# The Mamba scan of a two-layer decoder: state sums and dt*u*B made by TensorE in 64x64 tiles

**Profile.** How to read it: one execution, slowest core, us unless ns; L and a number is a source line. 1 busy time by engine, 2 the same in 40 slices (tenths; PEclk the granted TensorE clock), 3 DMA queues, 4 the chain that set the end, 5 groups by cost and what they waited for, 6 DMA issues and landing times. The chain is left out here.

```text
span 877.7 us, 14518 instructions
## 1 busy us (share of the span) xinstructions
PE 722.6 (82%) x4318; PEld 530.6 (60%) x4321; DVE 695.3 (79%) x1515; ACT 550.1 (63%) x1383; POOL 515.2 (59%) x545
## 2 busy tenths in 40 slices
PE   5899999999999886299999149869899999961465
PEld 3588888888888774198897024345455555641333
DVE  6777788888898874877787456796999999769957
ACT  2545555555565553276676766688998788209286
POOL 2067777777777863255553572437999899624211
PEclk9999999999999999599999559979999999995679
DMA  8735000000000500058857330032322223010001
GB/s 318 240 145 240 1 1 1 8 1 7 8 1 7 206 7 13 19 165 214 237 164 124 90 102 19 3 119 70 99 97 96 87 92 110 0 49 0 0 13 36
DMA packets 30171, 70.52 MB, mean 80 GB/s; under 512 B 5456, under 2 KB 19472, under 8 KB 28176
## 3 DMA queue, kind: packets, MB, share of 16 engines
q1 hardware_dynamic: 25536, 57.15, 18.5%
q0 software_dynamic: 4560, 12.46, 6.6%
HBM read 59.17 MB, written 10.42 MB: 79 GB/s over the span
## 5 line engine op out<-in xcount | busy, mean ns | idle before, releaser
L1911 POOL TENSOR_TENSOR arena<-arena 128x1024 f32<-128x1024 f32 x63 | 148.5, 2387 | 38.6 <-DVE arena L1834 23.4
L1834 DVE TENSOR_TENSOR_SCAN arena<-arena,ps 128x1024 f32<-128x1024 f32 x64 | 143.9, 2277 | 15.1 <-PE ps L1536 8.0
L1557 PE MATMUL ps<-arena 128*128 128x512 f32 x256 | 120.1, 592 | 0.0
L648 PE MATMUL ps<-arena 128*128 128x128 f32 (+1 forms) x768 | 101.5, 283 | 0.9 <-PEq L376 0.9
L648 PEld LDWEIGHTS ps<-arena 128*128 128x128 f32 (+1 forms) x768 | 92.1, 194 | 13.7 <-issue 12.6
L853 ACT ACTIVATE arena<-arena 128x128 f32<-128x128 f32 x256 | 98.8, 390 | 1.2 <-DVE arena L777 1.1
L1089 POOL DMA_INDIRECT arena<-tokens,arena x63 | 60.7, 964 | 59.5 <-PE ps L1125 42.3
L861 ACT ACTIVATE arena<-ps 128x512 f32<-128x512 f32 x64 | 38.2, 597 | 86.6 <-PE ps L667 86.6
L1694 ACT ACTIVATE arena<-arena 128x1016 f32<-128x1016 f32 x64 | 72.2, 1135 | 18.2 <-DVE arena L1834 18.1
L1709 ACT ACTIVATE arena<-arena 128x256 f32<-128x256 f32 x192 | 81.3, 495 | 0.1
L908 POOL TENSOR_TENSOR arena<-arena 128x512 f32<-128x512 f32 x64 | 66.7, 1043 | 22.5 <-DVE arena L783 22.5
(11 more groups left out here) (330 smaller groups left out, 1610.8 us busy)
## 6 DMA issues: line engine op xcount, KB each, us to landing
arena<-c_rows SPq DMA_DIRECT2D x32, 512.0 KB, 3.6
arena<-in_E_gu SPq DMA_DIRECT2D x8, 1024.0 KB, 13.4
expert_out<-arena SPq DMA_DIRECT2D x63, 128.0 KB
arena<-in_E_dn SPq DMA_DIRECT2D x1, 4096.0 KB, 12.9
arena<-in_ctxT SPq DMA_DIRECT2D x2, 1024.0 KB, 5.1
arena<-in_A_o SPq DMA_DIRECT2D x1, 2048.0 KB, 15.5
arena<-in_X_o SPq DMA_DIRECT2D x1, 2048.0 KB, 21.9
arena<-in_F_w SPq DMA_DIRECT2D x4, 512.0 KB, 5.5
```

What stands on the lines that cost most here:

```text
L648: t = eng.matmul(ps[:, i % 2, j * P:(j + 1) * P], L["wq"][0:L["kc"], c, GH * g + j, :], src[0:L["kc"], c, b * P:(b + 1) * P], start=c == 0 ...
L1557: t = eng.matmul(ps[:, 2 * k + r, :], ident, half(hC[s % 4], r), start=False, stop=n == ST - 1)
L1834: eng.tensor_tensor_scan(hst[s % 4], dA[s % 4], psD[s % 2].rearrange("p k m -> p (k m)"), 0.0, ALU.mult, ALU.add).then_inc(h_ready, 1)
L1911: eng.tensor_tensor(hC[s % 4], hst[s % 4], Csb[i % 4], ALU.mult).then_inc(hC_ready, 1)
```

**Timings so far.**

- time, median of 3 runs: 880.86 us (879.38 to 882.98)
- profiled execution: 879.86 us, span 877.7 us
- TensorE matmul busy: 722.6 us, 82%
- VectorE busy: 695.3 us, 79%
- ScalarE busy: 550.1 us, 63%
- GpSimd busy: 515.2 us, 59%

**Computes.**

```python
# x: (8, 128, 256). Attention, cross attention, mixture of experts, then this block (D_INNER 512, STATE 16),
# then a WKV recurrence and a ternary feed-forward.
x_ssm = jnp.einsum('bld,ed->ble', xc, x_proj_w)
dt = jax.nn.softplus(x_ssm[..., -1:] * dt_w[:, 0] + dt_b)
B_p = x_ssm[..., :STATE]
C_p = x_ssm[..., STATE:2 * STATE]
A = -jnp.exp(A_log)
def step(h, inp):
    dt_t, B_t, C_t, u_t = inp
    dA = jnp.exp(dt_t[..., None] * A)
    h = dA * h + (dt_t * u_t)[..., None] * B_t[:, None, :]
    y_t = jnp.sum(h * C_t[:, None, :], axis=-1) + D_param * u_t
    return (h, y_t)
_, ys = jax.lax.scan(step, h0, (seq_first(dt), seq_first(B_p), seq_first(C_p), seq_first(xc)))
y = jnp.swapaxes(ys, 0, 1)
y = y * _silu(z)
return jnp.einsum('ble,de->bld', y, out_proj_w) + residual
```

**Patch.** dt*u*B is now made for all 16 states in one way. For every state and block of 128 tokens ScalarE (GpSimd for the first two of the 32 pairs) writes B times a 64x64 identity, once for each half of the partitions (`diagB`); TensorE multiplies the token-major dt*u by that diagonal block, in tiles of 64 rows and 64 columns, so that product and transpose are one step. Each slot has two phases, so that the two row halves never write to one PSUM bank at once; between the phases TensorE waits for its own semaphore. The sum of h*C is made in 64x64 tiles too, for two slots together, again in two phases. For the second half of the tokens the two halves of 64 channels of a tile come out swapped; so z is projected swapped there, and the output projection uses weights swapped the same way. The split of B into bf16 parts, the spreading matmuls and VectorE's 16 products go. All four channel tiles of dt and dt*u are made ahead of the first scan. The scaling of the residual moves from GpSimd to ScalarE.

```diff
-                def dBu_in(s):
+                def dBu(s):
+                    i, c, d = state(s), channels(s), s % 2
                     if s >= 2:
                         eng.wait_ge(h_ready, s - 1)
-                    n, k, d = state(s) % ST, s % 2, s % 2
-                    if direct(s):
+                    if i < 2:
+                        eng.wait_ge(diagB_first, i + 1)
+                    else:
+                        eng.wait_ge(diagB_ready, i - 1)
+                    eng.wait_ge(dtuT_ready, c + 1)
+                    for phase in range(2):
+                        if phase:
+                            eng.wait_ge(dBu_part, s + 1)
+                        for j in range(HB):
+                            for r in range(2):
+                                k = r ^ phase
+                                b = HB * k + j
+                                rows = slice(r * R, (r + 1) * R)
+                                at = j * P + r * R
+                                for e in range(2):
+                                    cols = slice(e * R, (e + 1) * R)
+                                    t = eng.matmul(psD[d][cols, k, at:at + R], dtuT[rows, b, c, cols],
+                                                   diagB[rows, i % 2, b, :], start=True, stop=True)
+                        t.then_inc(dBu_done if phase else dBu_part, 1)
+
+                def y_rows(s, r, weights, src, start, stop):
+                    k = s % 2
+                    rows = slice(r * R, (r + 1) * R)
+                    for e in range(2):
+                        to = slice((r ^ e) * R, ((r ^ e) + 1) * R)
+                        t = eng.matmul(ps[to, 2 * k + e, :], weights[rows, rows], half(src[rows], e), start=start, stop=stop)
+                    return t
+
+                def y_pair(s, phase):
+                    eng.wait_ge(hC_ready, s + 2)
+                    if phase:
+                        eng.wait_ge(y_part, s // 2 + 1)
+                    elif s:
+                        eng.wait_ge(y_done, s)
...
+                    mine = (s + phase, s + 1 - phase)
...
+                    for r in range(2):
+                        t = y_rows(mine[r], r, ident, hC[mine[r] % 4], False, last)
...
-                    j = turned_before(state(s))
-                    eng.wait_ge(sT_ready, NB * (j + 1))
-                    for b in range(NB):
-                        at = (b % 4) * P
-                        t = eng.transpose(psD[d][:, b // 4, at:at + P], sT[:, j % 2, b, k * P:(k + 1) * P], ident)
-                    t.then_inc(dBuT_done, 1)
...
                 for s in range(SLOTS + 2):
                     if 0 < s < SLOTS - 1:
-                        dBu_in(s + 1)
+                        dBu(s + 1)
...
-                    if s >= 2:
-                        y_sum(s - 2)
+                    if 3 <= s < SLOTS + 1:
+                        pair = (s - 3) // 2 * 2
+                        y_pair(pair, (s - 3) % 2)
...
+                def scaled(i):
+                    n = i % ST
+                    eng.wait_ge(dBu_done, 2 * (i - 1))
+                    for b in range(NB):
+                        t = eng.activation(diagB[:, i % 2, b, :], id64, ACT.Copy, scale=B_tok[:, b, n:n + 1])
+                    t.then_inc(diagB_ready, 1)
...
-                def dBu_of(s):
-                    eng.wait_ge(B_done, direct_before(s) + 1)
-                    psB = psD[s % 2].rearrange("p k m -> p (k m)")
-                    eng.tensor_tensor(psB, dtu[:, channels(s)], psB, ALU.mult).then_inc(dBu_ready, 1)
...
-                dt_and_dtu(1)
+                for c in range(CT):
+                    dt_and_dtu(c)
```

More of the change, by code:

```diff
@@ L1376, in decoder @@
         dtu_ready, dtuT_done, dtuT_ready = sem("dtu_ready"), sem("dtuT_done"), sem("dtuT_ready")
-        id3 = view(53152, E)
-        id3_ready, sel_ready = sem("identity3"), sem("sel_ready")
+        w_out_sw = view(51104, 1024, "p (k m) -> p k m", k=CT)
+        id64 = view(52128, R)
+        diagB = view(4096, 2 * NB * R, "p (d b m) -> p d b m", d=2, b=NB)
+        id64_ready = sem("identity64")
         s_negA, res_step = sem("negA_step"), sem("residual_step")
@@ L1410, in channels @@
             return 2 * (s // (2 * ST)) + s % 2
[L1412 to L1419, removed]
         def out_project(eng, b, tiles):
+            w = w_out if b < HB else w_out_sw
             for c in tiles:
-                t = eng.matmul(ps[:, 4 + b % 4, 0:D], yg[:, c, b * P:(b + 1) * P], w_out[:, c, :],
+                t = eng.matmul(ps[:, 4 + b % 4, 0:D], yg[:, c, b * P:(b + 1) * P], w[:, c, :],
                                start=c == 0, stop=c == CT - 1)
@@ L1430, in _ @@
             def _(eng):
+                load(eng, "w_out_sw", w_out_sw, a["M_out_swapped"])
                 for k in range(2):
                     eng.wait_ge(bcf_ready, k + 1)
-                    eng.dma_start(half(c_rows, k), half(bcf[2 * E + ST:3 * E], k)).then_inc(c_stored, 16)
+                    eng.dma_start(half(c_rows, k), half(bcf[ST:2 * ST], k)).then_inc(c_stored, 16)
                 eng.wait_ge(c_stored, 32)
@@ L1459, in bc_dt @@
                             eng.wait_ge(xc_ready, CT * k + n + 1)
-                            t = eng.matmul(ps[0:3 * E + 1, PROJ_BANK[k], :], w_bc[:, c, :], half(xc[:, c], k),
+                            t = eng.matmul(ps[0:E + 1, PROJ_BANK[k], :], w_bc[:, c, :], half(xc[:, c], k),
                                            start=n == 0, stop=n == CT - 1)
@@ L1466, in dt_rows @@
                     eng.wait_ge(bcf_ready, k + 1)
-                    eng.matmul(ps[:, k, :], ones[3 * E:3 * E + 1, :], half(bcf[3 * E:3 * E + 1], k),
+                    eng.matmul(ps[:, k, :], ones[E:E + 1, :], half(bcf[E:E + 1], k),
                                start=True, stop=True).then_inc(dt_done, 1)
@@ L1486, in gate_rows @@
                     k, m = Z_TILES[n]
-                    project(CT + m, Z_BANK[n], k).then_inc(z_done, 1)
+                    if k == 0:
+                        t = project(CT + m, Z_BANK[n], k)
+                    else:
+                        for c in range(DC):
+                            for e in range(2):
+                                at = (CT + m) * P + e * R
+                                t = eng.matmul(ps[(1 - e) * R:(2 - e) * R, Z_BANK[n], :], w_in[:, c, at:at + R],
+                                               half(hT[:, c], k), start=c == 0, stop=c == DC - 1)
+                    t.then_inc(z_done, 1)
                 gate_rows(0)
@@ L1506, in _ @@
                 dt_rows(1)
-                for n in range(Z_FIRST, Z_FIRST + Z_MOVED):
-                    gate_rows(n)
                 def turn_dtu(c):
@@ L1539, in skip_term @@
[L1539 to L1542, removed]
-                    else:
[L1544 to L1551, removed]
+                    if i < 2:
+                        eng.wait_ge(diagB_first, i + 1)
+                    else:
+                        eng.wait_ge(diagB_ready, i - 1)
@@ new lines, in y_rows @@
+                def y_rows(s, r, weights, src, start, stop):
+                    k = s % 2
+                    rows = slice(r * R, (r + 1) * R)
+                    for e in range(2):
+                        to = slice((r ^ e) * R, ((r ^ e) + 1) * R)
[7 more added lines that the diff above has]
+                        eng.wait_ge(y_done, s)
+                    first, last = state(s) % ST == 0, state(s) % ST == ST - 1
+                    if first and not phase:
+                        if s:
+                            eng.wait_ge(y_gated, 2)
+                        else:
+                            eng.wait_ge(dtuT_ready, CT)
+                            eng.wait_ge(diag_in, KCONV + CT)
+                    mine = (s + phase, s + 1 - phase)
+                    if first:
+                        for r in range(2):
+                            c = channels(mine[r])
+                            y_rows(mine[r], r, diagD[:, c], xc[:, c], True, False)
+                    for r in range(2):
+                        t = y_rows(mine[r], r, ident, hC[mine[r] % 4], False, last)
+                    if phase:
+                        t.then_inc(y_done, 2)
+                    else:
+                        t.then_inc(y_part, 1)
@@ L1552, in y_sum, with y_last @@
+                def y_last(s):
+                    k = s % 2
                     if s == SLOTS - 1:
@@ L1555, in y_sum @@
                         eng.wait_ge(hC_ready, s + 1)
-                    for r in range(2):
-                        t = eng.matmul(ps[:, 2 * k + r, :], ident, half(hC[s % 4], r), start=False, stop=n == ST - 1)
-                    t.then_inc(y_done, 1)
[L1560 to L1563, removed]
-                eng.wait_ge(z_moved, Z_MOVED)
-                dBu_in(1)
-                eng.wait_ge(zz_ready, 2 * CT)
@@ L1567, in _ @@
[L1567 to L1572, removed]
+                    eng.wait_ge(y_done, s)
```

(98 more changed lines are left out.)

56 lines of the change are left out of this document (14 added, 42 removed).

**Predicted.** TensorE was taken to bound the scan: sum 0.95, small products 1.2 to 2.0 and wait 0.25 us, likeliest 2.7 a slot against 2.97. That gives 17 us over 64 slots, less some 2 for the head: 865 us, range 838 to 922.

**Outcome.** Faster: a run takes 2.5% less time than it did.

The changed kernel takes 858.55 us (855.36 to 860.92, 4 runs) against 880.29 us before: ratio 0.9746, 95% interval 0.9703 to 0.9789, so 21.7 us faster. The profiled execution took 856.85 us, with a span of 854.6 us.

The account below looks back on a forecast made before the run.

Parts of the forecast that it names:

- TensorE sets the pace, at 2.97 us a slot: Scan of 64 slots, kernel before: TensorE needs 1.09 us for eight transposes and 1.88 us for the sum, 2.97 us.
- Four tiles side by side halve the sum, to about 0.95 us: TensorE's sum over states: in 64x64 tiles, four overlapping, it falls from 1.88 to about 0.95 us a slot.
- The small products take 1.2 to 2.0 us, and 0.25 us for the wait between phases: TensorE's dt*u*B per slot: 64 instructions, estimated 1.2 to 2.0 us, plus some 0.25 us waiting for itself between phases.
- the row that this estimate started from: Profile row taken as nearest to the small products, 64 rows by 64 columns: 4.0 us for 64 instructions.
- the slow case: TensorE's 128 small instructions a slot don't overlap four deep: 2.5 us or more, slot 3.7 us, kernel 925 us; slower 0.36.
- VectorE and ScalarE set no pace: Scan stretch: VectorE loses 16 products of 1206 ns, ScalarE keeps about its load; neither sets the pace.
- The head, with all four tiles of dt ahead of the first scan, gives up some 2 us: Ahead of the first scan: making all four dt tiles there gives back some 2 us of the gain (estimate).
- Over 64 slots 17 us: Whole scan: 0.27 us a slot, from 2.97 to likeliest 2.7, gives 17 us over 64 slots.

**Why the prediction was right, and where a step missed.**

The forecast was 865 us, faster, with a range of 838 to 922 us; the kernel took 858.55 us. The main cause of the measured gain is that the sum over states takes half of TensorE's time, that VectorE's 16 products are gone, and that the first slots are no longer held up by the work on dt and by ScalarE's scalings with their transposes. So the 64 scans follow each other more closely: from the first start to the last it is 156.4 us in place of 182.4. This comes in two parts.

From the ninth scan to the last it is 137.5 us in place of 148.1. TensorE's sum over states takes 0.86 us a slot in four tiles in place of 1.72, and VectorE's 16 products are gone. These two edits alone, on the kernel before, took that stretch to 138.1 us, with ScalarE's scalings as long as ever. That trace is of the fastest of five runs (866.29 us); their median was 871.24 us, 6.8 us less than the kernel before. The tiled sum can't be missed: with a sum over all 128 rows put back, half of it in two column tiles, the changed kernel took 924.7 us.

From the first scan to the ninth it is 18.9 us in place of 34.3. The two edits gave 3.2 us of these 15.4. With dt and dt*u of channel tiles 2 and 3 made late again, the changed kernel had 26.8 us there (its first scan started 3.2 us earlier) and took 863.95 us, 5.4 us more by the medians (some 11 by the ratios to the kernel before). The rest goes, by difference, to the new way to dt*u*B, under which the third scan no longer waits for ScalarE's scalings and transposes (5.63 us of waiting in the kernel before); no run separates it.

- **"TensorE sets the pace, at 2.97 us a slot."** Half right, and the size was wrong. I added two busy times that overlap. From start to start, eight transposes and a sum took 0.87 + 1.72 = 2.59 us. The average of 2.90 us came from two other things: slots whose product VectorE makes itself last 1.21 + 2.29 = 3.50 us, and the first slots had gaps. My statement that the slots come 2.97 us apart in the steady stretch was also off: from 600 to 730 us it was 2.78 us.
- **"Four tiles side by side halve the sum, to about 0.95 us."** Right: 0.86 us from start to start. With the sum in tiles alone, on the kernel before, the time was 870.94 us, 8.6 us less.
- **"The small products take 1.2 to 2.0 us, and 0.25 us for the wait between phases."** At the low end: 1.25 us with the wait in it. Thirty-two instructions of a phase take 0.69 us, the last one's 0.22 us included, so they start 15 ns apart (0.47 us over 31). What it hangs on is that neighbours in the program lie on four different tiles: with the same products sorted by tile they took 2.69 us and the kernel 930.97 us. TensorE's slot came to 2.11 us where I had 2.7. I had read the row that this estimate started from wrongly: its tiles are 64 rows by 128 columns, not 64 by 64. And the 925 us that I gave the slow case lay outside my own range.
- **"VectorE and ScalarE set no pace."** For VectorE this step failed. Its 16 products bound their slots at 3.50 us; leaving them out alone, on the kernel before, gave 4.1 us. ScalarE stood close behind: four scalings of 256 columns and one decay took 2.63 us a slot, as much as TensorE's 2.59. Scalings of 64 columns take 2.01 us for eight in place of 3.39. But behind the ninth scan the relief is worth 0.6 to 3.7 us at most: with the long scalings kept and the two edits made, that stretch took 138.1 us, against 134.4 to 137.5 in three traces with the short ones. What it is worth in the first slots no run shows by itself. With needless copies that filled ScalarE to 127.81 of 130 us, more than before the change, the changed kernel took 870.11 us; so ScalarE has little room left.
- **"The head, with all four tiles of dt ahead of the first scan, gives up some 2 us."** This step missed most. The first scan starts 0.4 us later in the pair of traces (575.9 against 575.5 us; 574.9 to 580.8 in four more traces with the same order ahead of it), which fits a small loss. What I had put at nothing is what the first slots win by it and by the new dt*u*B: 15.4 us up to the ninth scan, more than all that follows. On the kernel before the early place alone gave nothing (879.27 us): the first eight slots won 7.0 us, the first scan came 4.8 us later, and the third scan still waited for the transposes.
- **"Over 64 slots 17 us."** From the ninth scan on it was 10.6 us, and 2.5 us were lost behind the last scan. There VectorE's last product with C took 2.95 us in place of 1.22.
- **Errors leaned against each other.** TensorE's relief was larger than I had it (0.48 us a slot, not 0.27), but it could be used only to where VectorE (2.29 us a scan), GpSimd (2.39 us a product) and ScalarE come next, so the steady part was smaller than forecast; and the first slots, forecast at a loss of 2 us, gave the larger part. That the forecast fell within 7 us is partly luck.

In kernel time the steps don't add up: sum in tiles 8.6 us, VectorE's products 4.1 us, both together 6.8 us (interval of the ratio 0.9907 to 0.996, which overlaps with that of the tiled sum alone). From the ninth scan to the last they do in the traces: 5.8, 3.6, and 10.0 us together. How the first slots' gain splits between ScalarE's shorter scalings, the place of dt and TensorE's clock stays open beyond the 5.4 us of kernel time for the place of dt. No run put back the old scalings in the first slots alone.

**What to carry to other kernels.**

When four engines each need 85% or more of a stretch, as here (TensorE 124, VectorE 122, GpSimd 118 and ScalarE 114 of 130 us), price each engine's slot from start to start, not by busy time, and look at each kind of slot: a relief of one engine is worth only the distance to the next. Load an engine in a test no more than it was loaded before, counted over all kinds of slots, or the test shows only that it is full. Small TensorE products were cheap here when neighbours in program order went to different tiles and no other tile shape came between them. Look at the first slots of a pipelined loop by themselves, counted from the first start: here they held more than half of the gain.

**What the runs showed of the hardware.**

TensorE's instructions of 64 columns in 64x64 tiles started 15 ns apart on average when four tiles took turns, and 56 ns apart (32 in 2.00 us with the last one's 0.27) for 64 rows by 128 columns elsewhere in the kernel. The Trainium skill ("TensorE: Matmul & The Clock Gate", section "Wait — 56ns, not 53.3ns?") puts a floor of about 25 ns under start-to-start however few the columns; across four tiles the trace goes below it, and the measurement decides.

Each change of tile shape cost TensorE some 0.17 us, three of them 0.5 us a slot, in the changed kernel with the sum back at 128 rows. The kernel before with the sum in tiles and without VectorE's products agrees: at 691 us its transposes took 1.02 us in place of 0.87. The Trainium skill ("TensorEngine Tiling (Array Packing)", section "Key Properties") says that a change of tiling mode, not of tile, drains TensorE; the 3.47 us slot against 2.97 us of work agrees.

VectorE's product of two operands in SBUF took 1.23 us alone and 3.26 us when it came upon a running product of GpSimd. Timeline of the kernel before:

```profile
579.14 5.64 POOL L1911 TENSOR_TENSOR arena<-arena 128x1024 f32<-128x1024 f32 x2 [15.20 <-DMA arena<-c_rows]
...
582.61 3.26 DVE L1775 TENSOR_TENSOR arena<-arena 128x1024 f32<-128x1024 f32 x1
```

GpSimd's pair ends at 584.78 us and VectorE's operation at 585.87 us, 1.09 us later, a little less than the 1.23 us that it takes alone: until GpSimd was done it had done next to nothing. The scans, which read one operand from PSUM, kept their 2.29 us beside GpSimd. The last product with C, 2.95 us in place of 1.22, is the same: it starts at 734.63 us while GpSimd is busy to 736.50 us. The Trainium skill ("SBUF — State Buffer", section "SBUF: two separate sides") describes a shared pair of ports that VectorE takes whole for an operation with two SBUF inputs and GpSimd for its own, the later one blocked until the first is done; the trace agrees.

TensorE's granted clock also differed in the first slots. In the kernel before it was 0.50 (1.2 GHz) from 578 to 580 us, after TensorE had been busy for only 0.26 us from 574 to 576 us, and the 16 transposes of two tiles of dt*u took 3.60 us there; it was 0.50 again from 584 to 590 us, and TensorE did next to nothing from 582 to 586 us. In the kernel after it stayed at 1.00 through this stretch, and 8 such transposes took 1.06 to 1.09 us. What the clock alone cost stays open: with dt early in the kernel before it was 0.86 over the 25 us from 575 us on, against 0.80, and the time was the same, but that is a small difference.
